# Feed-forward stage: transposes by transposing transfers from SyncE instead of TensorE

**Profile.** How to read it: one execution, slowest core, us unless ns; L and a number is a source line. 1 busy time by engine, 2 the same in 40 slices (tenths; PEclk the granted TensorE clock), 3 DMA queues, 4 the chain that set the end, 5 groups by cost and what they waited for, 6 DMA issues and landing times. The chain is left out here.

```text
span 1099.2 us, 20392 instructions
## 1 busy us (share of the span) xinstructions
PE 922.9 (84%) x7066; PEld 476.6 (43%) x7066; DVE 727.9 (66%) x1544; ACT 600.0 (55%) x842; POOL 202.3 (18%) x241
## 2 busy tenths in 40 slices
PE   3259674898999998999999999989545899999996
PEld 3148652453444543544534445433112454554552
DVE  6867675766666764666666757674205788888872
ACT  6835456554544553554545545545205677777774
POOL 0069320000100100100101101000003234334330
PEclk8569977798999998999999999999877899999998
DMA  5192297333332432433334334331315021121111
GB/s 177 62 333 103 61 326 238 122 94 115 105 118 83 144 101 89 123 104 103 122 105 141 113 95 135 100 95 61 96 44 200 10 84 59 58 86 57 65 60 39
DMA packets 75831, 121.61 MB, mean 111 GB/s; under 512 B 7856, under 2 KB 41456, under 8 KB 74736
## 3 DMA queue, kind: packets, MB, share of 16 engines
q1 hardware_dynamic: 69168, 107.70, 31.2%
q10 hardware_dynamic: 6592, 12.98, 3.5%
HBM read 81.79 MB, written 38.54 MB: 109 GB/s over the span
## 5 line engine op out<-in xcount | busy, mean ns | idle before, releaser
L1119 DVE TENSOR_REDUCE attention_mx<-attention_R 128x1 f32<-128x320 f32 x640 | 282.4, 482 | 186.1 <-PE attention_R L713 182.5
L713 PE MATMUL attention_R<-attention_ks,attention_qs 96*128 96x320 bf16 x640 | 157.4, 314 | 45.0 <-DMA attention_qs<-parts_scratch 28.5
L953 ACT ACTIVATE attention_pr<-attention_ST 128x640 f32<-128x640 f32 x160 | 112.3, 704 | 137.4 <-PE attention_ST L733 136.1
L953 ACT ACTIVATE room<-attention_ST 128x640 f32<-128x640 f32 x160 | 112.4, 704 | 114.6 <-PE attention_ST L733 111.3
L733 PE MATMUL attention_ST<-attention_qs,attention_ks 98*128 98x320 bf16 (+1 forms) x768 | 144.7, 309 | 0.6 <-ACT room L953 0.6
L713 PEld LDWEIGHTS attention_R<-attention_ks,attention_qs 96*128 96x128 bf16 x640 | 57.3, 99 | 173.7 <-DVE attention_mx L1119 78.4
L802 PE MATMUL attention_PJ<-woT,attention_aT 128*96 128x512 f32 (+1 forms) x192 | 98.5, 627 | 15.1 <-POOL attention_aT L1076 11.0
L1071 POOL TENSOR_TENSOR attention_qp<-attention_rr,attention_qp 128x320 bf16<-128x320 f32 x40 | 33.0, 824 | 382.5 <-ACT attention_qp L928 382.5
L779 PE MATMUL attention_PJ<-attention_xT,wqT 128*128 128x320 f32 x256 | 95.3, 473 | 3.5 <-DVE attention_rr L1112 3.1
L1134 DVE RECIPROCAL room<-room 128x80 f32<-128x80 f32 x128 | 80.8, 638 | 11.0 <-DMA room<-outs_scratch 11.0
L1371 PE MATMUL ffn_PG<-gT,ffn_xqT 128*128 128x512 bf16 x320 | 85.3, 390 | 2.1 <-issue 1.1
(11 more groups left out here) (213 smaller groups left out, 1456.8 us busy)
## 6 DMA issues: line engine op xcount, KB each, us to landing
outs_scratch<-room SPq DMA_DIRECT2D x32, 320.0 KB, 6.0
parts_scratch<-attention_qp SPq DMA_DIRECT2D x40, 240.0 KB, 5.9
room<-in_L_ffn_w_down_dram SPq DMA_DIRECT2D x8, 1024.0 KB, 6.3
attention_qs<-parts_scratch SPq DMA_DIRECT2D x32, 240.0 KB
attention_qs<-parts_scratch SPq DMA_DIRECT2D x32, 160.0 KB
room<-outs_scratch SPq DMA_DIRECT2D x32, 160.0 KB
attention_aT<-outs_scratch SPq DMA_DIRECT2D x32, 160.0 KB
ffn_ha<-h_scratch SPq DMA_DIRECT2D x20, 256.0 KB, 3.5
```

Source lines behind the costliest of these rows:

```text
L713: mm(R[:, k, 0:SEQ], qsf[p][0:KR, 128 * t:128 * t + 128], ks[par][0:KR, 2 * p + t // 10, :], start=True, stop=True).then_inc(c_m.sem, 1)
L953: nc.scalar.activation(pr[p % 2][:, unit // 2, 2 * (unit % 2):2 * (unit % 2) + 2, :], ST[n % 2][:, :, 0:SEQ], ACT.Exp).then_inc(c_e.sem, 1)
L1119: nc.vector.reduce_max(mx[p % 2][:, t:t + 1], R[:, t % 2, 0:SEQ], axis=AX.X).then_inc(c_mr.sem, 1)
```

**Starting point.**

| | before |
|---|---|
| time, median of 3 runs (lowest to highest) | 1096.12 us (1092.36 to 1099.32) |
| profiled execution: time, span | 1101.06 us, 1099.2 us |
| mean granted TensorE clock | 0.915 of full speed |
| busy: PE, DVE, ACT, POOL | 922.9, 727.9, 600.0, 202.3 us |
| DMA | 75831 packets, 121.61 MB |
| feed-forward stage, first row load issued to end | 820 to 1099 us |

**Task.**

```python
def _quant_weight(w):
    scale = jnp.mean(jnp.abs(w)) + EPS
    wq = jnp.clip(jnp.round(w / scale), -1.0, 1.0)
    return (wq, scale)

def _quant_act(x):
    s = jnp.max(jnp.abs(x), axis=-1, keepdims=True) / 127.0 + EPS
    xq = jnp.clip(jnp.round(x / s), -128.0, 127.0)
    return (xq, s)

def _qlinear(x, w):
    wq, ws = _quant_weight(w)
    xq, xs = _quant_act(x)
    y = jnp.einsum('bsi,oi->bso', xq, wq)
    return y * xs * ws

def _L0_ffn_ref(x, w_gate, w_up, w_down):
    gate = jax.nn.silu(_qlinear(x, w_gate))
    up = _qlinear(x, w_up)
    return _qlinear(gate * up, w_down)

h = h + _L0_ffn_ref(_layernorm(h, axis=-1), w_gate, w_up, w_down)   # h: (8, 320, 512), hidden width 2048
```

**Patch.** The transposes of `xq`, `hq` and the quantised down weights become DMA transfers with `transpose=True`, issued from SyncE, from SBUF to SBUF; the TensorE transposes, their PSUM buffers and the copies out of PSUM go. The hidden values of a tile go in two transfers (128 x 1024), the rows in one (128 x 512), each of the four weight pieces in one (128 x 2048). The first step of rounding the rows goes from VectorE to ScalarE, behind the second silu; the clips of the rows stay on VectorE but move behind the third product, with the lower clip done before the transfer instead of after the transpose. The down product gets a second PSUM buffer. SyncE's loop is unrolled over the 20 tiles.

```diff
         PG = [m.ps(f"PG{i}", [128, 512]) for i in range(2)]
         PU = [m.ps(f"PU{i}", [128, 512]) for i in range(2)]
-        PX = m.ps("PX", [128, 8, 128], BF16)
-        PH = [m.ps(f"PH{i}", [128, 8, 128], BF16) for i in range(2)]
-        PD = m.ps("PD", [128, 512])
+        PD = [m.ps(f"PD{i}", [128, 512]) for i in range(2)]
...
+                def transpose_x(t, half, par, reused):
+                    sp.wait_ge(c_xq.sem, c_xq.this(t))
+                    if reused:
+                        sp.wait_ge(c_gu.sem, c_gu.this(t - 2))
+                    sp.dma_start(xqT[par][:], xq[par][:], transpose=True).then_inc(c_xe[par].sem, 16)
+
+                def transpose_hidden(t, half, par, h, reused):
+                    if h == 0 and reused:
+                        sp.wait_ge(c_dn.sem, c_dn.this(t - 2))
+                    sp.wait_ge(c_ht2.sem, c_ht2.this(t, h + 1))
+                    sp.dma_start(hqT[par][:, 8 * h:8 * h + 8, :], hq[par][:, 1024 * h:1024 * h + 1024], transpose=True).then_inc(c_hc[par][h].sem, 16)
+
                 def step(t, half, par, has):
+                    prev = half if par else half - 1
                     if has(2):
                         if has(0):
                             sp.wait_ge(c_xq.sem, c_xq.this(t))
                         sp.dma_start(ha[par][:], h1d[bass.ds((t + 2) * 128, 128), :]).then_inc(ca[par].sem, 16)
                         if not has(1):
                             sp.dma_start(bo[:], I["bo"].partition_broadcast(128)).then_inc(s_bo, 16)
+                    if has(-1):
+                        transpose_hidden(t - 1, prev, 1 - par, 0, has(-3))
...
                         sp.dma_start(out[bass.ds((t - 2) * 128, 128), :], oo[par][:]).then_inc(co[par].sem, 16)
-                steps(sp, step)
+                    if has(0) and not has(-1):
+                        for r in range(4):
+                            sp.wait_ge(s_q, r + 1)
+                            sp.dma_start(dT[:, :, 128 * r:128 * r + 128], qb[r % 2][:], transpose=True).then_inc(s_t[r % 2], 16)
+                    if has(1):
+                        transpose_x(t + 1, half + par, 1 - par, has(-1))
+                    if has(-1):
+                        transpose_hidden(t - 1, prev, 1 - par, 1, has(-3))
+                for t in range(-2, NTI + 2):
+                    step(t, t // 2, t % 2, lambda d: 0 <= t + d < NTI)
...
-                def transpose_hidden(t, par, h):
-                    pe.wait_ge(c_ht2.sem, c_ht2.this(t, h + 1))
-                    pe.wait_ge(c_hc[h].sem, c_hc[h].last(t))
-                    for c in range(8):
-                        k = 8 * h + c
-                        ins = T(PH[h][:, c, :], hq[par][:, 128 * k:128 * k + 128], P["identb"][:])
-                    ins.then_inc(c_htp.sem, 1)
+                def down(t, half, par, h, reused=False):
+                    pe.wait_ge(c_hc[par][h].sem, c_hc[par][h].this(half))
+                    if h == 0 and reused:
+                        pe.wait_ge(c_o.sem, c_o.this(t - 2))
+                    for k in range(8 * h, 8 * h + 8):
+                        ins = mm(PD[par][:], hqT[par][:, k, :], dT[:, k, :], start=(k == 0), stop=(k == 15))
+                    if h == 1:
+                        ins.then_inc(c_dn.sem, 1)
 
                 def step(t, half, par, has):
-                    if has(-1) and not has(-2):
-                        for e in s_e:
-                            pe.wait_ge(e, 4)
+                    prev = half if par else half - 1
                     if has(0):
-                        pe.wait_ge(c_xe.sem, c_xe.this(t))
+                        pe.wait_ge(c_xe[par].sem, c_xe[par].this(half))
                         gate_up(t, par, 0)
                     if has(-2):
-                        down(t - 2, par, 1)
+                        down(t - 2, half - 1, par, 1)
                     if has(0):
-                        for n in (1, 2):
+                        for n in (1, 2, 3):
                             gate_up(t, par, n)
-                            if not has(-1):
-                                down_piece(n - 1)
                     if has(-1):
-                        transpose_hidden(t - 1, 1 - par, 0)
-                    if has(0):
-                        gate_up(t, par, 3)
-                        if not has(-1):
-                            down_piece(2)
-                    if has(1):
-                        pe.wait_ge(c_xq.sem, c_xq.this(t + 1))
-                        pe.wait_ge(c_xe.sem, c_xe.this(t))
-                        for c in range(4):
-                            ins = T(PX[:, c, :], xq[1 - par][:, 128 * c:128 * c + 128], P["identb"][:])
-                        ins.then_inc(c_xt.sem, 1)
-                    if has(0) and not has(-1):
-                        down_piece(3)
-                    if has(-1):
-                        down(t - 1, 1 - par, 0)
-                        transpose_hidden(t - 1, 1 - par, 1)
-
-                def down(t, par, h):
-                    pe.wait_ge(c_hc[h].sem, c_hc[h].this(t))
-                    if h == 0:
-                        pe.wait_ge(c_o.sem, c_o.this(t - 1))
-                    for k in range(8 * h, 8 * h + 8):
-                        ins = mm(PD[:], hqT[par][:, k, :], dT[:, k, :], start=(k == 0), stop=(k == 15))
-                    if h == 1:
-                        ins.then_inc(c_dn.sem, 1)
-
...
                         act.wait_ge(c_ht1.sem, c_ht1.this(t, k // 2 + 1))
+                        act.wait_ge(c_hc[par][k // 2].sem, c_hc[par][k // 2].last(half))
                         A(hq[par][:, h], hid[par][:, h], ACT.Identity, bias=P["cst"][:, 1:2]).then_inc(c_ht2.sem, 1)
 
-                def copy_hidden(t, par, h):
-                    act.wait_ge(c_htp.sem, c_htp.this(t, h + 1))
-                    nc.scalar.copy(hqT[par][:, 8 * h:8 * h + 8, :], PH[h][:]).then_inc(c_hc[h].sem, 1)
+                def round_x(t, par):
+                    act.wait_ge(c_ch.sem, c_ch.this(t, 6))
+                    A(hc[par][:], hc[par][:], ACT.Identity, scale=sc[par][:, IX:IX + 1], bias=P["cst"][:, 0:1]).then_inc(c_xr.sem, 1)
 
                 def step(t, half, par, has):
-                    if has(-2):
-                        copy_hidden(t - 2, par, 1)
+                    if has(1) and not has(0):
+                        round_x(t + 1, 1 - par)
+                        for r in range(3):
+                            round_down(r)
                     for n in range(4):
                         if has(-1):
-                            if n == 3:
-                                copy_hidden(t - 1, 1 - par, 0)
                             for k in ((0,), (1, 2), (3,), ())[n]:
-                                round_hidden(t - 1, 1 - par, k)
+                                round_hidden(t - 1, half if par else half - 1, 1 - par, k)
                         if has(0):
                             act.wait_ge(c_gu.sem, c_gu.this(t, n + 1))
                             A(sg[n % 2][:], PG[n % 2][:], ACT.Silu, scale=sc[par][:, SXG:SXG + 1]).then_inc(c_si.sem, 1)
-                            if n and not has(-1):
-                                copy_down(n - 1)
+                            if n == 1 and has(1):
+                                round_x(t + 1, 1 - par)
                             if n == 1 and not has(-1):
                                 round_down(3)
-                    if has(0) and not has(-1):
-                        copy_down(3)
 
...
                         tt(s(SXG), s(SX), P["ws"][:, 0:1], ALU.mult)
                         tt(s(SXU), s(SX), P["ws"][:, 1:2], ALU.mult)
-                        link(ts(hc[par][:], hc[par][:], s(IX), ROUND, ALU.mult, ALU.add), 7)
-                        ts(xq[par][:], hc[par][:], ROUND, 127.0, ALU.subtract, ALU.min).then_inc(c_xq.sem, 1)
+                        dve.wait_ge(c_xr.sem, c_xr.this(t))
+                        dve.wait_ge(c_xe[par].sem, c_xe[par].last(half))
+                        ts(xq[par][:], hc[par][:], ROUND, 127.0, ALU.subtract, ALU.min).then_inc(c_xc.sem, 1)
+                        dve.wait_ge(c_xc.sem, c_xc.this(t))
+                        ts(xq[par][:], xq[par][:], -128.0, None, ALU.max).then_inc(c_xq.sem, 1)
                     return row_steps, rounding
...
                     for n in range(4):
-                        if has(1) and n == 3:
-                            dve.wait_ge(c_xt.sem, c_xt.this(t + 1))
-                            ts(xqT[1 - par][:], PX[:, 0:4, :], -128.0, None, ALU.max).then_inc(c_xe.sem, 1)
                         if has(0):
                             dve.wait_ge(c_si.sem, c_si.this(t, n + 1))
                             stn(hid[par][:, 512 * n:512 * n + 512], PU[n % 2][:], s(SXU), sg[n % 2][:], ALU.mult, ALU.mult).then_inc(c_mu.sem, 1)
                             if not has(-1):
                                 quantise_down(n)
-                                if n:
```

(50 more changed lines are left out.)

**After the run.** Slower: a run takes 3.2% more time than it did.

| | before | after |
|---|---|---|
| time, median | 1096.57 us (1092.36 to 1099.32, 4 runs) | 1128.59 us (1127.34 to 1139.86, 4 runs) |
| ratio to before, 95% interval | | 1.0317 [1.0277, 1.0356]: slower |
| profiled execution: span | 1099.2 us | 1125.2 us |
| its feed-forward stage, first row load issued to end | 820.1 to 1099.2: 279.0 us | 812.4 to 1125.2: 312.8 us |
| per tile, mean from the second to the twentieth tile | 11.58 us | 13.58 us |

The stage began 8 us apart in the two profiled executions, in code that the change does not touch, so the stage is compared by its own length: 33.8 us more, which fits the 32 us between the medians. The time per tile is read from the starts of the maximum over the hidden values, one per tile: in the trace after, the second at 863.96 and the twentieth at 1108.32 us, 18 tiles in 244.36 us.

The account below looks back on a forecast made before the run. The prediction took an 11.55 us loop, as long as TensorE's work, to bound each tile; a new loop through the rows' transfer makes about 15 us, +3.4 us x 20 = +69 us, so 1165 us, range 1112 to 1290.

Parts of the forecast that it names:

- The steady stage can hardly get shorter: Steady feed-forward tiles: a second loop of 11.55 us with 0.06 us of slack holds no transpose or copy the change removes.
- A transfer in a new loop: Next tile's rows, before its first gate-up block: 9.9 us plus some 4 us of transfer, about 15 us per tile.
- Start and end "as even": Stage's start, four weight pieces transposed ahead of the second tile's rows, and its end: taken as even.
- The second hidden half queued behind it: Steady tiles: the second hidden half's transfer queues behind the rows' transfer of some 4 us; no size of its own.
- TensorE loses clock by waiting: Steady tiles: TensorE, idle some us per tile, loses clock; eight matmuls took 3.60 us after 2.59 us of idleness.
- The strongest rival in the prediction: Steady stage: TensorE alone sets the period, all transfers land in slack, 24 us won, 1072 us; faster given 0.07.

**Why the prediction was right, and what it mis-sized.**

The kernel became slower, 1096.57 to 1128.59 us, and the main cause is a new loop through the transfer of the rounded rows. The transfer stands, with 2.63 us from issue until TensorE goes on, in a loop that each tile must run through before the next can begin: 10.14 us of matmuls, silus, roundings and clips, then the transfer. With the rows alone put back on TensorE, and hidden values and weights left to the transfers, the kernel took 1098.6 us, 0.9999 of the time before [0.9973, 1.0024]. That run also put the rounding back on VectorE and the clips behind the second product, so it gives the price of the rows' whole new path and not of the transfer by itself.

Times per tile here are means from the second to the twentieth tile, read from the traces.

- **Where the time went.** Per tile 11.58 us became 13.58. With unused matmuls put into TensorE's wait, so that its clock stayed at full speed, a tile took 12.70. So the new loop accounts for 12.70 - 11.58 = 1.12 us and the clock for 13.58 - 12.70 = 0.88 us, over 18 tiles 20 and 16 us; the start of the stage added 1.6 us and its end gave 3.7 us back. Together that is the 33.8 us by which the stage grew.
- **"The steady stage can hardly get shorter": right.** The prediction held that a loop of rounding, products and maximum is as long as TensorE's work, 11.55 us, and contains nothing that the change removes. With the rows on TensorE and the second hidden half transferred ahead of load and store, no transfer was waited for, TensorE had 0.8 us of idleness per tile, and a tile still took 11.55 us in most cases (mean 11.59). That kernel took 1090.73 us, but what it won (ratio 0.9887 [0.984, 0.9935]) it won at the stage's start, 6.5 us, and end, 3.1 us, where the down weights are turned round and the last tile drains. The transposes that leave TensorE in the steady tiles are worth nothing here until that loop is shortened. The prediction gave the loop 0.06 us of slack, the time from the second product's end to the fourth gate-up block. It had none: in the kernel before and in this one, where TensorE waits 0.8 us for that product, the block begins the same 0.06 us after it in every steady tile. So the loop, and not TensorE's 20.00 of 20.00 us, already set the pace before.
- **"A transfer in a new loop": right in kind, too large in size.** The prediction let the next tile's rows be rounded late and then transferred before that tile can begin. The loop without the transfer was put at 9.9 us and measured 10.14. The transfer was put at some 4 us, which no row showed, and measured 2.5 us from issue to landing, no slower than the plain 256 KB load's 2.9, and 2.63 until TensorE went on. This was the mis-sized term: at 1.4 us too much it is about all by which a tile was put too long (15 us against 13.58), and over the 20 tiles of the forecast it makes 28 of the 37 us between the 69 us forecast and the 32 measured.
- **Start and end "as even": right by luck.** They gave 2.1 us back together, but the start holds a wait that the prediction passed over: the second tile's rows, issued behind the four weight pieces, kept TensorE idle for 11.63 us at one stretch, and 4.6 of these they lay clipped and waited to be issued. The start took 51.6 us, against 49.9 before and 43.0 with the rows back on TensorE, so what the weights' transfers may have saved there, the rows' place in the queue took back.
- **"The second hidden half queued behind it": wrong for this order.** The prediction also counted on the second half of the hidden values being late. TensorE's matmuls did not wait for it, and its weight loads waited for the halves 2.2 us in all between 900 and 1060 us, against 24.5 us of the matmuls for the rows. It became right as soon as the rows were out of the way: with the rows transferred earlier the kernel took 1130.76 us, no better, since the half, issued last, landed 4.7 us after its issue and TensorE waited up to 2.7 us per tile for it.
- **"TensorE loses clock by waiting": right.** In the kernel after, the granted clock fell to the lower of its two levels, 1.2 GHz instead of 2.4, after 9 of 17 waits of mostly 2.0 us, and the matmuls behind them were slow (four in up to 1.9 us instead of 1.03). With eight unused matmuls put into each wait the granted clock was 1.00, a tile took 12.70 us with none of them long, and the kernel 1118.8 us in place of 1128.59. The Trainium skill's page "TensorE: Matmul & The Clock Gate" describes this in its section "HAM oscillation — how this bites in real kernels": a kernel that waits for a DMA in each round, there for longer than here, starts every next round on the slow clock. This trace agrees in kind, but only about every second tile paid.
- **The place, not the amount.** With every transfer kept, but the rows clipped earlier and rows and second half issued ahead of load and store, the kernel took 1111.48 us, 1.009 of the time before [1.0062, 1.0119], and a tile 12.24 us; what was waited for then was a row load that came late. So about two thirds of the loss lay in the order, and not in transposing transfers as such. Whether an order exists that costs nothing stays open.

The strongest rival in the prediction, 24 us won because TensorE alone sets the pace, is refuted by the 11.55 us per tile that stayed with TensorE idle for 0.8 us of them.

**What to carry to other kernels.**

Before taking work from the busiest engine, look for a loop over the other engines with the same period; here one set the pace although TensorE showed as busy for 20.00 of 20.00 us, and taking transposes from TensorE bought nothing in the steady tiles. A transposing transfer of rows or of half a tile's hidden values took 2.5 to 4.5 us from issue to landing (medians by size and place), so it belongs where that much slack exists, and its producer and its place in the issuing queue must be early enough; here, moving one late transfer forward made the next one late. A wait on TensorE can cost twice, once in itself and once in the clock after it.

**What the runs showed of the hardware.**

A 128 x 512 bf16 transposing transfer held SyncE for 1.19 us and landed 2.5 us after issue. A 128 x 1024 one held it for 1.2 to 1.5 us and landed after 3.1 us, but after 4.4 to 4.5 us (medians of two runs; 3.8 to 5.7) when 512 KB of plain load and store had been issued just ahead of it on the same queue; moved ahead of them, the same transfer landed after 3.1 us. Three of the four 128 x 2048 weight pieces landed after 4.2 to 4.3 us. The Trainium skill's page "VectorE: DVE Perf Modes" gives, in "The three transpose paths", 390 ns for a 128 x 128 block on TensorE and 1309 ns by DMA. No run here moves a single block. By the landing times of 4, 8 and 16 blocks, 2.5, 3.1 and 4.2 us, each block more adds about 0.15 us (an estimate), so most of the time of a small transfer does not grow with its blocks.

Whether the granted clock falls does not follow from the length of a wait alone: in the steady tiles of the kernel after it fell after 9 of 17 waits of 1.9 to 3.4 us, but not after the longest; with the rows earlier after 4 of 17 waits of 1.8 to 3.5 us; with the rows back on TensorE after none of 17 waits of 1.0 to 2.2 us; and never after the 0.3 us that the unused matmuls left.
